# Spreading routing coefficients: two chunks at a time, one in each row half of the array

## The chip, the cores and the metric

The kernel runs on one core of one Trainium2 chip. The metric is the device time of one execution in microseconds; the median of several runs counts. PE (TensorE) does matmuls, DVE (VectorE) and ACT (ScalarE) work element by element and can read the matmuls' accumulators (PSUM), POOL (GpSimd) works on SBUF, and SP (SyncE) issues DMAs. Each engine takes its instructions in the order in which the program gives them, and the engines wait for each other by semaphores.

## The reference, cut to what matters

The reference is a stack of four layers on 16 batches of 128 rows with 128 features: an attention with a geometric bias, a quantized feed-forward layer, a second attention-like layer (an mLSTM), and a mixture of experts. The change is in the last, with some preparation for it in the third:

```python
x_flat = x.reshape(T, h)                                   # x normalised
shared_out = silu(x @ shared_gate_w) * (x @ shared_up_w) @ shared_down_w
router_probs = softmax(x_flat @ router_w)                  # 16 experts
topk_probs, topk_idx = top_k(router_probs, 2)
coeff = einsum('tk,tke->te', topk_probs, one_hot(topk_idx, 16))
for g, u, d, c in experts:                                 # F = 64 each
    acc += (silu(x_flat @ g) * (x_flat @ u)) @ d * c[:, None]
out = x + acc + shared_out
```

Every row has a coefficient for each of the 16 experts, zero for all but two of them. The kernel runs all experts on all rows and multiplies by the coefficient before the down product.

## The kernel before, in words

**The last stage (`moe_phase`).** The 16 batches are taken in 4 tiles of 4 batches (512 columns), and the 16 experts with 64 hidden features each in 8 chunks of two experts (128 hidden features): 32 chunks, counted by n, with `t, e = divmod(n, 8)`. Operands are split in fp16 high and low parts, so that each product is three matmuls (`PARTS`). For a chunk, TensorE makes the gate product into psEG and the up product into psEU (`routed`, 6 matmuls of 512 columns). ScalarE makes silu of psEG (`gate`, into act_g), VectorE multiplies it with psEU (`prod`) and then with psEC, in which the coefficients stand spread over hidden features and rows (`inter`). ScalarE writes inter in fp16 (`high`), POOL writes the remainder in fp16 (`low`), and TensorE makes the down product into psEY (`routed_down`, 12 matmuls of 128 columns, three chunks later: `LAG = 3`). psEG, psEU and psEC have two buffers each (`BANKS = 2`), the tiles in SBUF four (`RING = 4`). A shared expert is a ninth chunk of each tile (`shared`, `shared_down`).

**The coefficients.** VectorE finds the two best experts of each row and writes the coefficients as a sum of three bf16 parts into coef3 (`NSPLIT = 3`, lines 2235 to 2238: three casts, two subtractions between them). TensorE transposes coef3 by batches (`turn_coefficients`), into parts of psEY that are not in use yet; there 3 x 16 = 48 rows (`K3`) hold part and expert, and the columns are the rows of x. ScalarE copies that to coefT (`coefT_out`). `coefficients(n)` is one matmul of 512 columns per chunk: a constant matrix `spread` of zeros and ones (48 rows with something in them, 128 columns for each chunk) times coefT. It runs over the full height of the array, 128 rows; coefT is zeroed beforehand, so that the rows beyond 48 add nothing. TensorE's order in the loop is, for each n: `routed(n)`, `coefficients(n)`, `routed_down(n - 3)`. `coefficients(n)` waits until inter of chunk n - 2 has been read out of the same buffer (`inter_ready`, n - 1).

**The stage before (`mlstm_phase`, loop from line 1816).** It goes over the 16 batches b, with two groups g each. TensorE makes `exponents(b)` (L1874 full height; L1882 six rows), `scores(b)` (L1894, 48 rows in either half of the array) and `values(b - 2)` (L1904). ScalarE makes decays and the fp16 high part of cmat, VectorE the products in between, and POOL the low part of cmat (L1857), for which `values` waits. At batches 2, 4, 6, 8 and 10 (`made_at`) POOL also makes constants for the last stage (`routing_constants`): order_i and a zeroed spread at 2; a zeroed coefT (L1843) and desc at 4; an affine_select over spread (L1848) at 6, 8 and 10, each of which writes ones for one of the three parts. The semaphore moe_const tells the last stage that desc (1) and spread (2) are there.

**Other products with fewer rows.** In the first layer's loop `maxima` (L881) makes eight bf16 matmuls with 64 rows and 128 columns, in turn in the upper and the lower half of the array, into two banks. The products ahead of them (L895) and behind (L900) use the full height.

Of the kernel before, what the change touches and what calls it, by code (L numbers as in the profile page):

```python
# [16 lines left out]
P = 128  # L17
# [34 lines left out]
def after(eng, sem, value):  # L52

    if isinstance(value, int) and value <= 0:
        return
    eng.wait_ge(sem, value)
# [41 lines left out]
def build(nc, T, out, stage):  # L98
    ctx = ExitStack()
    with ctx:  # L100
        def sb(name, shape, dt=F32, where=ctx):
# [41 lines left out]
            moe_hi=ctx.enter_context(nc.semaphore("moe_hi")),  # L143
            moe_lo=ctx.enter_context(nc.semaphore("moe_lo")),
            moe_const=ctx.enter_context(nc.semaphore("moe_const")),
            q_ready=ctx.enter_context(nc.semaphore("ffn_q_ready")),
        )
        for_attention = ExitStack()
# [1153 lines left out]
def layernorm_all(v, steps, count, order, dve, first, bnst, mv, rstd, eps=LN_EPS):  # L1302

    aggregate(v, order, mv, bnst, range(first, B))
    order.sync()
    v.tensor_scalar(rstd[:], mv[:, :, 1], eps, None, ALU.add).then_inc(steps["asked"], 1)
    dve.wait_ge(steps["given"], count)
    order.then(v.reciprocal(rstd[:], rstd[:]))
    v.scalar_tensor_tensor(out=steps["shift"][:], in0=mv[:, :, 0], scalar=-1.0, in1=rstd[:], op0=ALU.mult,
                           op1=ALU.mult).then_inc(steps["shift_ready"], 1)  # L1310
# [296 lines left out]
def mlstm_phase(nc, T, sb, scope, x_sb, ctx_sb, ctxT2, ident, identb, bnst, mv, rstd, steps, later, ahead):  # L1607
# [208 lines left out]
    with ExitStack() as loop, nc.Block() as block:  # L1816
# [12 lines left out]
        @block.gpsimd  # L1829
        def _(pool):  # L1830
            order = steps["pool"].on(pool)
            made_at = (2, 4, 6, 8, 10)
            order.add(nc.gpsimd.tensor_tensor(v2[:, 1, :, :, 0:HW1], ctx_sb[:].rearrange("p b (h e) -> p b h e", h=H1),
                                              v2[:, 0, :, :, 0:HW1], ALU.subtract))

            def routing_constants(b):

                spread, order_i = later["spread"], later["order_i"]
                if b == made_at[0]:
                    order.add(nc.gpsimd.iota(order_i[:], pattern=[[-1, E1]], base=E1, channel_multiplier=0))  # L1840
                    order.add(nc.gpsimd.memset(spread[:], 0.0))
                if b == made_at[1]:
                    order.add(nc.gpsimd.memset(later["coefT"][:], 0.0))  # L1843
                    order.sync()
                    nc.gpsimd.tensor_copy(later["desc"][:], order_i[:]).then_inc(later["moe_const"], 1)
                if b in made_at[2:]:
                    part = made_at.index(b) - 2
                    order.then(nc.gpsimd.affine_select(out=spread[:], in_=spread[:], compare_op=ALU.not_equal,  # L1848
                                                       fill=1.0, base=-E1 * part,
                                                       pattern=[[-2, EC], [-1, 2], [0, FX]], channel_multiplier=1))  # L1850
                if b == made_at[-1]:
                    pool.sem_inc(later["moe_const"], 1)

            for b in range(B):
                for g in range(G):
                    pool.wait_ge(chi_ready, G * b + g + 1)
                    nc.gpsimd.tensor_tensor(cmat2[:, b % 3, 1, g], cmat[:, b % 2, g], cmat2[:, b % 3, 0, g],  # L1857
                                            ALU.subtract).then_inc(clo_ready, 1)
                routing_constants(b)
            for t in range(4):  # L1860
                bs = slice(4 * t, 4 * t + 4)
                pool.wait_ge(y_ready, t + 1)
                nc.gpsimd.tensor_tensor(x_sb[:, bs], x_sb[:, bs], xn[:, bs], ALU.add).then_inc(x_ready, 1)
# [163 lines left out]
def moe_phase(nc, sb, scope, x_sb, ident, identb, bnst, mv, rstd, steps, later, out):  # L2027
# [25 lines left out]
    key = sb("key", [P, B, E1], F32, scope)  # L2053
    pick = sb("pick", [P, 2, B, E1], F32, scope)
    rest = sb("rest", [P, B, E1], F32, scope)
    coef3 = sb("coef3", [P, B, NSPLIT, E1], BF16, scope)
    act_g = sb("act_g", [P, RING, TG * P], F32, scope)
    prod = sb("prod", [P, RING, TG * P], F32, scope)
    inter = sb("inter", [P, RING, TG * P], F32, scope)
# [24 lines left out]

    def coef_bank(t):

        return flat(psY[1 - t % 2][:]).bitcast(BF16)[0:K3, TG * P * (t // 2):TG * P * (t // 2) + TG * P]

    def downs(n):

# [3 lines left out]
    def flat(a):  # L2094
        return a.rearrange("p b d -> p (b d)")

    with nc.Block() as block:
# [38 lines left out]
        def _(act):  # L2136
# [20 lines left out]

            def coefT_out(t):
                act.wait_ge(coef_psum, t + 1)
                nc.scalar.copy(flat(coefT[0:K3, TG * t:TG * t + TG]), coef_bank(t)).then_inc(coefT_ready, 1)  # L2160

            def gate(n):
                act.wait_ge(gu_psum, NT + n + 1)
# [30 lines left out]
        def _(dve):  # L2194
            v = nc.vector
            order = steps["dve"].on(dve)
            layernorm_all(v, steps, 5, order, dve, B - TG, bnst, mv, rstd)
            for t in range(NT):
                dve_normalises(v, steps, t, xn, x_sb, mv, rstd)
# [12 lines left out]
            order.then(v.tensor_tensor(rest[:], psR, over(best), ALU.subtract))  # L2212
            dve.sem_inc(shifted, 1)

            dve.wait_ge(const_ready, 2)
            for k in range(2):
                if k:
                    order.then(v.scalar_tensor_tensor(out=key[:].rearrange("p b e -> p (b e)"),
# [14 lines left out]
            order.then(v.reciprocal(best[:], best[:]))  # L2233
            order.then(v.tensor_tensor(prob[:], prob[:], over(best), ALU.mult))
            for part in range(NSPLIT):
                order.then(v.tensor_copy(coef3[:, :, part], prob[:]))
                if part < NSPLIT - 1:
                    order.then(v.tensor_tensor(prob[:], prob[:], coef3[:, :, part], ALU.subtract))
            v.engine_nop().then_inc(coef_ready, 1)

            def residual(t):
# [25 lines left out]
        def _(pe):  # L2267
# [50 lines left out]
            def coefficients(n):  # L2318

                t, e = divmod(n, EC)  # L2320
                if e == 0:
                    pe.wait_ge(coefT_ready, t + 1)
                after(pe, inter_ready, n - BANKS + 1)
                mm_(psC[n % BANKS][:], spread[:, e].rearrange("k a f -> k (a f)"), coefT[:, TG * t:TG * t + TG],  # L2324
                    start=True, stop=True).then_inc(c_psum, 1)

            def routed_down(n):
                t, e = divmod(n, EC)
                if e == 0:
                    after(pe, y_ready, t - 1)  # L2330
                pe.wait_ge(lo_ready, n + 1)
                down(t, e, inter2[:, n % RING], t == NT - 1 and e == 0, e == EC - 1)

            def turn_coefficients(t):
                for j in range(TG):
                    mm = nc.tensor.transpose(coef_bank(t)[:, P * j:P * j + P],
                                             coef3[:, TG * t + j].rearrange("p k e -> p (k e)"), identb[:])
                mm.then_inc(coef_psum, 1)

            for t in range(NT):  # L2340
# [3 lines left out]
            pe.wait_ge(coef_ready, 1)  # L2344
            turn_coefficients(0)
            turn_coefficients(1)
            pe.wait_ge(const_ready, 2)
            for n in range(BANKS):
                coefficients(n)
            for t in (2, 3):  # L2350
                pe.wait_ge(coefT_ready, t - 1)
                turn_coefficients(t)
            for n in range(EC * NT):
                if n >= BANKS:
                    routed(n)
                    coefficients(n)
                if n >= LAG:
                    if (n - LAG) % EC == 0 and n - LAG < EC * (NT - 1):
                        shared_down((n - LAG) // EC)
                    routed_down(n - LAG)  # L2360
            for n in range(EC * NT - LAG, EC * NT):
                if n == EC * NT - 2:
                    shared_down(NT - 1)
                routed_down(n)
# [28 lines left out]
```

## Time and profile before

| what | value |
|---|---|
| median of 3 runs | 563.91 us (563.46 to 566.45) |
| span of the profiled execution | 563.5 us (the page gives no other time of that execution) |
| TensorE busy | 457.3 us (81%), 5685 matmuls |
| VectorE busy | 424.2 us (75%) |
| ScalarE busy | 379.5 us (67%) |
| POOL busy | 229.6 us (41%) |
| mean granted TensorE clock | 0.852 of 2.4 GHz |

Busy shares are means over stages with different limits, so each stage is read by itself. Times in the rows are from the start of the span. A matmul's duration in a row is that of one matmul through the pipeline; what a row of matmuls costs is seen from the starts of the rows that follow. The loop of the last stage runs from about 488.6 to 555.8 us, its head (normalisation, router, shared expert, first two chunks) from 467.9 us, and the loop of the stage before from about 404 to 453 us.

### The profile page before, as it was taken

What the parts mean: (1) busy time and instruction counts of PE and PEld (TensorE: products, weight loads), DVE (VectorE), ACT (ScalarE), POOL (GpSimd) and SP (SyncE); (2) the same over time, 40 slices, a digit from 0 to 9 for tenths busy, and PEclk for the clock granted to TensorE, in tenths of its full rate; (3) what the DMA queues carried; (4) which work ended last, traced back from release to release, by engine and by line L of the source; (5) the groups of instructions that cost most, each with busy time, mean ns of one, the idle gap of its engine ahead of it and who ended that gap; (6) DMA issues with size and microseconds to landing.
All of it is one profiled execution on the core that took longest, in us unless ns stands there. A gap on an engine that the chain in (4) does not pass through costs nothing. (4 is left out here: it accounts for less than half of the span.)

```text
span 563.5 us, 15069 instructions
## 1 busy us (share of the span) xinstructions
PE 457.3 (81%) x5685; PEld 342.1 (61%) x5685; DVE 424.2 (75%) x1003; ACT 379.5 (67%) x704; POOL 229.6 (41%) x213
## 2 busy tenths in 40 slices
PE   6257789999999999999999967464497804999997
PEld 5245577887878888788887763143254503466665
DVE  7976768887787887877887759875389787866665
ACT  4575577787888878887787447865397713855453
POOL 3640444324242441423324214012699940366562
PEclk9558989999999999999999996575555555999999
DMA  9202400000000000000000006003200000000001
GB/s 224 82 0 69 99 2 2 2 3 0 0 0 0 0 2 2 1 0 0 0 0 1 2 2 100 14 2 86 41 2 2 3 0 1 1 1 20 20 1 39
DMA packets 19239, 11.67 MB, mean 21 GB/s; under 512 B 10064, under 2 KB 17128, under 8 KB 19192
## 3 DMA queue, kind: packets, MB, share of 16 engines
q1 hardware_dynamic: 18220, 10.07, 8.0%
q0 software_dynamic: 384, 0.60, 0.5%
q8 instruction: 30, 0.49, 0.4%
q10 hardware_dynamic: 588, 0.36, 0.2%
q14 instruction: 17, 0.14, 0.1%
HBM read 6.64 MB, written 1.05 MB: 14 GB/s over the span
## 5 line engine op out<-in xcount | busy, mean ns | idle before, releaser
L824 POOL TENSOR_TENSOR gprob<-gprob 128x512 f16<-128x512 f32 x64 | 74.8, 1169 | 139.5 <-ACT gprob L1045 139.4
L1141 DVE SCALAR_TENSOR_TENSOR gprob<-psG,prob 128x512 f32<-128x512 f32 x64 | 44.0, 687 | 19.5 <-ACT prob L1079 13.2
L1045 ACT CAST gprob<-gprob 128x512 f16<-128x512 f32 x64 | 39.6, 619 | 23.7 <-DVE gprob L1141 23.6
L903 PEld LDWEIGHTS psG<-kron,emb 128*128 128x128 f16 x768 | 48.7, 98 | 9.2
L903 PE MATMUL psG<-kron,emb 128*128 128x128 f16 x768 | 53.8, 220 | 0.0
L1134 DVE TENSOR_REDUCE negmax<-psM 128x4 bf16<-128x512 f32 x64 | 43.6, 682 | 11.6 <-PE psM L881 11.6
L2120 POOL TENSOR_TENSOR inter<-inter 128x512 f16<-128x512 f32 x30 | 34.7, 1159 | 23.7 <-ACT inter L2172 23.7
L1079 ACT ACTIVATE prob<-psS 128x512 f32<-128x512 f32 x64 | 34.6, 592 | 13.0 <-PE psS L895 12.9
L1027 ACT ACTIVATE qT<-aux,biasT 128x128 f32<-128x128 f32 x128 | 36.5, 368 | 8.0 <-PE aux L859 8.0
L891 PE MATMUL psS<-qT,kT 64*128 64x128 f32 x512 | 37.2, 284 | 5.7 <-ACT qT L1027 4.0
L2165 ACT ACTIVATE act_g<-psEG 128x512 f32<-128x512 f32 x32 | 19.1, 597 | 30.7 <-PE psEU L2287 30.2
L1857 POOL TENSOR_TENSOR cmat<-cmat 128x512 f16<-128x512 f32 x32 | 38.4, 1229 | 2.2 <-ACT cmat L1932 1.9
L2250 DVE TENSOR_TENSOR prod<-act_g,psEU 128x512 f32<-128x512 f32 x32 | 22.0, 687 | 22.7 <-ACT act_g L2165 22.6
L818 POOL TENSOR_TENSOR emb<-wave,emb 128x512 f16<-128x512 f32 x15 | 17.4, 1159 | 51.6 <-ACT emb L1071 51.6
L891 PEld LDWEIGHTS psS<-qT,kT 64*128 64x128 f32 x512 | 31.3, 187 | 9.7 <-issue 4.0
L912 PE MATMUL psV<-vx,gprob 128*128 128x65 f16 x768 | 34.2, 194 | 0.0
L1158 DVE TENSOR_TENSOR kT<-aux,biasT 128x512 f32<-128x512 f32 x32 | 22.0, 688 | 14.2 <-PE aux L859 14.2
L859 PE MATMUL aux<-xT,wT 128*128 (+1 forms) x384 | 28.6, 224 | 4.8 <-PEq L325 2.7
L1958 DVE SCALAR_TENSOR_TENSOR cmat<-psMS,decay 128x512 f32<-128x512 f32 x32 | 20.7, 684 | 15.5 <-ACT decay L1927 15.0
L925 PE MATMUL aux<-woT,attT 128*128 128x128 f32 x240 | 30.8, 281 | 1.6
L925 PEld LDWEIGHTS aux<-woT,attT 128*128 128x128 f32 x240 | 27.9, 191 | 4.0 <-DVE kT L1158 4.0
L1151 DVE TENSOR_TENSOR att<-psV,rsum 128x256 f32<-128x256 f32 x64 | 27.1, 424 | 3.9
(366 smaller groups left out, 1206.7 us busy)
## 6 DMA issues: line engine op xcount, KB each, us to landing
kS<-ctxT SPq DMA_DIRECT2D x24, 64.0 KB, 2.3
out_dram<-x_sb SPq DMA_DIRECT2D x4, 256.0 KB, 2.3
qS<-qT SPq DMA_DIRECT2D x12, 64.0 KB, 3.0
raw<-in_L_xattn_Wq_dram SPq DMA_DIRECT2D x1, 512.0 KB, 9.8
raw<-in_L_xattn_Wk_dram SPq DMA_DIRECT2D x1, 512.0 KB, 7.5
raw<-in_L_xattn_Wv_dram SPq DMA_DIRECT2D x1, 512.0 KB, 7.7
raw<-in_L_xattn_Wo_dram SPq DMA_DIRECT2D x1, 512.0 KB, 7.2
w<-in_L_ffn_w_dram SPq DMA_DIRECT2D x2, 256.0 KB, 2.8
```

The lines of the kernel that those rows point to most:

```text
L824: nc.gpsimd.tensor_tensor(gprob2[:, u % 2, 1], gprob[:, u % 2], gprob2[:, u % 2, 0], ALU.subtract).then_inc(gplo_ready, 1)
L891: mm_(psS[odd][:, j], kT[rows_of(h), par, h // 2], qT[rows_of(h), par, h // 2], start=(j == 0), stop=False, skip_group_check=True)
L903: mm = mm_(psG[:, :, GN * g:GN * g + GN], emb2[:, par, e_part, g], unit(kron2[:, w_part], u), start=False, stop=(g == NG - 1 and e_part == ...
L912: mm = mm_(v[:, j * (DK + 1):(j + 1) * (DK + 1)], gprob2[:, u % 2, p_part, j], vx2[:, par, v_part, h], start=(j == 0 and p_part + v_part = ...
L925: mm = mm_(bank[:, 0], attT[:, c], woT[:, c], start=(c == 0), stop=(c == CH - 1))
L1027: ins = nc.scalar.activation(qT[:, par, c], aux[frm][:, j], ACT.Identity, bias=biasT[:, c:c + 1])
L1045: nc.scalar.copy(gprob2[:, u % 2, 0], gprob[:, u % 2]).then_inc(gphi_ready, 1)
L1079: nc.scalar.activation(prob[:, u % 2], psS[u % 2][:], ACT.Exp, scale=DK ** -0.5 / W_UP ** 2).then_inc(prob_ready, 1)
L1134: v.tensor_reduce(negmax[:, u % 2], psM[u % 2][:], AX.X, ALU.max, negate=True).then_inc(negmax_ready, 1)
L1141: v.scalar_tensor_tensor(out=flat(gprob[:, u % 2]), in0=flat(psG[:]), scalar=1e-6 * G_UP, in1=flat(prob[:, u % 2]), op0=ALU.max, op1=ALU.m ...
L1857: nc.gpsimd.tensor_tensor(cmat2[:, b % 3, 1, g], cmat[:, b % 2, g], cmat2[:, b % 3, 0, g], ALU.subtract).then_inc(clo_ready, 1)
L2120: nc.gpsimd.tensor_tensor(inter2[:, ring, 1], inter[:, ring], inter2[:, ring, 0], ALU.subtract).then_inc(lo_ready, 1)
```

## The change

The 48 rows of the coefficients are there twice, in rows 0 to 47 and in rows 64 to 111, in coefT and in spread alike. Two chunks' products, n and n + 1, are then two matmuls of 48 rows behind each other, one in the upper and one in the lower half of the array, each into its own psEC buffer.

For this coef3 gets 2 x (3 + 1) parts of 16 columns; the three casts on VectorE write both copies at once, and the fourth part is zeroed by a VectorE memset at the head of the last stage. The transposes give 128 rows, and ScalarE copies all 128, so that the zeroing of coefT on POOL is left out. The second copy of spread is made by a DMA of 48 rows, issued by POOL after the last affine_select, with a semaphore of its own (spread_in). In TensorE's loop the pair is made at every second n only, behind `routed_down(n - 3)`, and it waits for inter of chunk n - 1.

```diff
                 if b == made_at[1]:
-                    order.add(nc.gpsimd.memset(later["coefT"][:], 0.0))
                     order.sync()
                     nc.gpsimd.tensor_copy(later["desc"][:], order_i[:]).then_inc(later["moe_const"], 1)
...
                 if b == made_at[-1]:
-                    pool.sem_inc(later["moe_const"], 1)
+                    order.sync()
+                    pool.dma_start(spread[P // 2:P // 2 + NSPLIT * E1], spread[0:NSPLIT * E1]
+                                   ).then_inc(later["spread_in"], 16)
...
-    coef3 = sb("coef3", [P, B, NSPLIT, E1], BF16, scope)
+    coef3 = sb("coef3", [P, B, 2, NSPLIT + 1, E1], BF16, scope)
...
-        return flat(psY[1 - t % 2][:]).bitcast(BF16)[0:K3, TG * P * (t // 2):TG * P * (t // 2) + TG * P]
+        return flat(psY[1 - t % 2][:]).bitcast(BF16)[:, TG * P * (t // 2):TG * P * (t // 2) + TG * P]
...
-                nc.scalar.copy(flat(coefT[0:K3, TG * t:TG * t + TG]), coef_bank(t)).then_inc(coefT_ready, 1)
+                nc.scalar.copy(flat(coefT[:, TG * t:TG * t + TG]), coef_bank(t)).then_inc(coefT_ready, 1)
...
             order = steps["dve"].on(dve)
+            order.add(v.memset(coef3[:, :, :, NSPLIT], 0.0))
             layernorm_all(v, steps, 5, order, dve, B - TG, bnst, mv, rstd)
...
-            dve.wait_ge(const_ready, 2)
+            dve.wait_ge(const_ready, 1)
...
             for part in range(NSPLIT):
-                order.then(v.tensor_copy(coef3[:, :, part], prob[:]))
+                order.then(v.tensor_copy(coef3[:, :, :, part], prob[:].unsqueeze(2).to_broadcast([P, B, 2, E1])))
                 if part < NSPLIT - 1:
-                    order.then(v.tensor_tensor(prob[:], prob[:], coef3[:, :, part], ALU.subtract))
+                    order.then(v.tensor_tensor(prob[:], prob[:], coef3[:, :, 0, part], ALU.subtract))
...
-                after(pe, inter_ready, n - BANKS + 1)
-                mm_(psC[n % BANKS][:], spread[:, e].rearrange("k a f -> k (a f)"), coefT[:, TG * t:TG * t + TG],
-                    start=True, stop=True).then_inc(c_psum, 1)
+                after(pe, inter_ready, n)
+                for z in range(BANKS):
+                    rows = slice(z * P // 2, z * P // 2 + K3)
+                    mm_(psC[(n + z) % BANKS][:], spread[rows, e + z].rearrange("k a f -> k (a f)"),
+                        coefT[rows, TG * t:TG * t + TG], start=True, stop=True).then_inc(c_psum, 1)
...
-                                             coef3[:, TG * t + j].rearrange("p k e -> p (k e)"), identb[:])
+                                             coef3[:, TG * t + j].rearrange("p z k e -> p (z k e)"), identb[:])
...
-            pe.wait_ge(const_ready, 2)
-            for n in range(BANKS):
-                coefficients(n)
+            pe.wait_ge(const_ready, 1)
+            pe.wait_ge(later["spread_in"], 16)
+            coefficients(0)
...
             for n in range(EC * NT):
                 if n >= BANKS:
                     routed(n)
-                    coefficients(n)
                 if n >= LAG:
                     if (n - LAG) % EC == 0 and n - LAG < EC * (NT - 1):
                         shared_down((n - LAG) // EC)
                     routed_down(n - LAG)
+                if n >= BANKS and n % BANKS == 0:
+                    coefficients(n)
```

## Rows read from the trace of the kernel before

**Rows 1.** Busy time by stages: from:to, length, then each engine's busy us (instructions), clock.

```profile
413.00:450.00 37.00, 31.56 (x501) 17.24 (x498) 32.12 (x53) 29.02 (x61) 36.51 (x30) 0.50 0.01 2
...
467.90:488.60 20.70, 14.98 (x108) 8.19 (x109) 15.95 (x46) 13.18 (x24) 1.12 (x1) 0.71 0.00 1
488.60:555.80 67.20, 67.18 (x592) 41.91 (x593) 43.32 (x64) 36.42 (x67) 42.69 (x38) 1.00 0.05 13
```

**Rows 2.** Chain of waits, one chunk of the last stage: start us, us, what.

```profile
505.14 0.65 PE psEG L2287 x3
505.78 0.65 PE psEU L2287 x3
506.43 0.22 PE psEC L2324
506.65 0.67 PE psEY L2294 x12
```

**Rows 3.** Timeline of one chunk in the loop: start us, us, engine, line, operation.

```profile
506.27 0.38 PE L2324 MATMUL psEC<-coefT,spread 128*128 128x512 bf16 x1
...
506.47 0.60 ACT L2165 ACTIVATE act_g<-psEG 128x512 f32<-128x512 f32 x1 [1.08 <-PE psEU L2287]
...
507.10 0.69 DVE L2250 TENSOR_TENSOR prod<-act_g,psEU 128x512 f32<-128x512 f32 x1 [0.77 <-ACT act_g L2165]
...
507.82 0.69 DVE L2257 TENSOR_TENSOR inter<-prod,psEC 128x512 f32<-128x512 f32 x1
```

**Rows 4.** Timeline of TensorE in the first layer, around products with 64 rows.

```profile
76.83 0.62 PE L895 MATMUL psS<-identb,negmax 128*128 128x128 bf16 x8
77.38 0.40 PE L881 MATMUL psM<-kT,qT 64*128 64x128 bf16 x8
77.71 0.39 PE L900 MATMUL psG<-spun,spin 128*128 128x512 f16 x1
```

**Rows 5.** Timeline of POOL in the stage before the last.

```profile
418.96 1.80 POOL L1843 MEMSET coefT<- 128x2048 bf16 x1
...
440.81 9.11 POOL L1857 TENSOR_TENSOR cmat<-cmat 128x512 f16<-128x512 f32 x8 [0.18 <-POOL spread L1848]
450.17 2.31 POOL L1857 TENSOR_TENSOR cmat<-cmat 128x512 f16<-128x512 f32 x2 [0.25 <-ACT cmat L1932]
```

**Rows 6.** Waits of TensorE there (total, times, longest), and two in the timeline.

```profile
PE psMN L1904 <- POOL cmat L1857: 7.2, 8, 1.8
...
423.35 0.81 PE L1904 MATMUL psMN<-v,cmat 128*128 128x17 f16 x24 [1.11 <-POOL cmat L1857]
...
443.19 0.81 PE L1904 MATMUL psMN<-v,cmat 128*128 128x17 f16 x24 [0.46 <-POOL cmat L1857]
```

**Rows 7.** Timeline of POOL: DMA issues, one with 128 rows, eight with 16.

```profile
3.99 0.58 POOL L431 DMA_DIRECT2D bo_in<-in_L_xattn_bo_dram  x1
...
388.26 3.95 POOL L1345 DMA_DIRECT2D qS<-qT  x8 [8.67 <-DVE qT L1751]
```

**Rows 8.** Timeline of VectorE: two memsets.

```profile
383.68 0.17 DVE L1747 MEMSET zeros<- 128x128 f32 x1
383.82 0.17 DVE L1748 MEMSET ones<- 128x128 f32 x1
```

**Rows 9.** Groups by line: busy us, mean ns of one, idle time before.

```profile
L2236 DVE CAST coef<-prob 128x256 bf16<-128x256 f32 x3 | 0.9, 294 | 0.1
...
L2002 DVE TENSOR_SCALAR factor<-factor 128x128 f32<-128x128 f32 x1 | 0.2, 226 | 0.0
```

**Rows 10.** Timeline: head of the last stage, and the first transposes of coefficients.

```profile
467.93 0.38 DVE L1299 BATCH_NORM_AGGREGATE mv<-bnst 128x2 f32<-128x6 f32 x4 [0.32 <-PEq L1816]
...
487.45 0.46 PEld L2336 LDWEIGHTS psEY<-identb,coef 128*48 128x48 bf16 x8 [0.58 <-DVEq L2239]
```

**Rows 11.** Timeline: filling of the loop, chunks 1 and 2.

```profile
490.78 0.69 DVE L2257 TENSOR_TENSOR inter<-prod,psEC 128x512 f32<-128x512 f32 x1
...
491.00 0.38 PE L2324 MATMUL psEC<-coefT,spread 128*128 128x512 bf16 x1
```

More of the change, by code:

```diff
@@ L145, in build @@
             moe_const=ctx.enter_context(nc.semaphore("moe_const")),
+            spread_in=ctx.enter_context(nc.semaphore("moe_spread_in")),
             q_ready=ctx.enter_context(nc.semaphore("ffn_q_ready")),
```

## The prediction

> **What bounds the kernel now.** I read the page first, then the table by stages, then the chain of waits through the last stage, then the timelines around the places that the diff touches. Three stretches matter. In the loop of the last stage TensorE is the bound: from 488.6 to 555.8 us it is busy 67.18 of 67.20 us at the full granted clock, and the next engine is far from that [rows 1]. The chain of waits runs through TensorE there without a gap; one chunk is 0.65 + 0.65 us of gate and up products, 0.22 us for the product that spreads the coefficients, and 0.67 us for 12 down products of 128 columns (0.056 us each): 2.19 us [rows 2]. At the head of that stage (467.9 to 488.6 us) TensorE is busy 14.98 of 20.70 us and waits in turn for VectorE and ScalarE [rows 1], so that what is added to VectorE there is exposed. In the stage before, POOL is the engine with work left over: eight of its cmat instructions follow each other for 9.11 us, and TensorE waits for POOL 8 times, 7.2 us in all [rows 5, 6].
>
> **The change part by part.** There are four terms, each against the profiled execution (span 563.5 us). The page gives that execution no other time. The median of the three runs, 563.91 us, is 0.4 us above the span, and I carry that offset over unchanged.
>
> *1. POOL in the stage before.* The zeroing of coefT goes: 1.80 us on POOL at 418.96 us [rows 5]. A DMA issue comes, behind the third affine_select at batch 10. The synchronisation put ahead of it costs nothing, because that instruction already waits for itself. Issues from POOL took 3.95 / 8 = 0.49 us with 16 rows and 0.58 us with 128 rows [rows 7]; 48 rows lie between, and I take 0.55. Behind the issue on POOL stand the cmat instructions of batch 11, and for those TensorE waited 0.46 us at 443.19 us [rows 6]. So the issue is exposed, as the memset was: from 423.35 us on TensorE's waits for POOL show that it always had room to come earlier (1.11 us in the first of them alone [rows 6]). Behind 443.19 us TensorE runs on its own, and POOL is idle only 0.25 us before its last two instructions [rows 5], so an earlier batch 11 ends the stage earlier by the same amount. Term: -1.80 + 0.55 = -1.25 us. Bounds: -1.80 + 0.49 = -1.3 if all arrives, and 0 if POOL's lead is lost to other work in between. The waits that could be saved between 423.35 and 443.19 us are larger than the lead, so I stay near the first. The landing of the DMA, near 445 us, is 40 us before its use.
>
> *2. VectorE's new memset of coef3.* It stands ahead of the first instruction of the stage, which started as soon as the barrier let it (0.32 us of idle time, put down to the barrier), and everything up to the transposes hangs on that instruction [rows 10]. It writes 512 elements in each partition. The nearest rows are two fp32 memsets of 128 elements, 0.14 us from start to start [rows 8]. At that rate 512 elements take 4 x 0.14 = 0.56 us. The trace has no bf16 memset on VectorE; half of that if two 16-bit elements go at a time, and at least the 0.14 of a row: 0.14 to 0.56. I take 0.54, since POOL's bf16 memset of 2048 elements, at 0.88 ns for one, shows no such gain either [rows 5]. The Trainium skill, "VectorE: DVE Perf Modes", section "Zero memsets can be issued as uint32", says that a memset takes a cycle for each element whatever its type, and half as many for bf16 if it is issued as 32-bit words; by the second reading this term would be 0.28 and the sum 0.26 us lower. No run here shows which it is.
>
> *3. Coefficients made twice.* Three casts write 512 elements where they wrote 256. One of 256 takes 0.294 us now, and a one-source fp32 instruction of 128 took 0.226 [rows 9], so 128 more elements cost 0.068 and 256 more cost 0.135: 3 x 0.135 = +0.40 us. If the repeated source takes that speed away, the rate doubles and a base of 0.16 + 512 x 1.04 ns = 0.69 gives 3 x 0.40 = +1.2. The lower bound is 0.2, half of the first. I take 0.40. TensorE's weight load had waited 0.58 us for the end of this chain [rows 10], so it is exposed. The two subtractions between the casts, ScalarE's copies of 512 columns (128 partitions for 48) and the transposes (128 columns for 48 as weights) keep their number of elements along the free dimension, and I cost them at nothing. 0.1 us in either direction is the bound, since ScalarE and TensorE wait for each other there.
>
> *4. The loop.* Before, 31 coefficient products stand between 488.6 us and the last up product (the 32nd lies behind it and off the path): 31 x 0.216 = 6.70 us. Now there are 16 pairs. Two products in different row halves do run beside each other in this trace: eight bf16 products with 64 rows and 128 columns (L881) take 0.33 us to the start of the next full-height product [rows 4], where eight in a row would take 8 x 0.056 = 0.45. But 0.33 is four pairs (0.22) and 0.10 more, and eight full-height products ahead of them take 0.55 for 0.45 [rows 4]. So going from full height to halves costs about 0.10 us, and going back costs about as much. Around every pair stand full-height products, so a pair costs 0.22 + 2 x 0.095 = 0.41 where two products cost 0.43. The first pair stands behind a wait anyway and pays the way back alone: 0.31. Sum: 0.31 + 15 x 0.41 = 6.46, -0.24 us. Bounds for a pair: 0.22 (no cost of going over) and 0.63 (no overlap and both ways).
>
> The skill is divided here. "TensorE: Matmul & The Clock Gate", Part 3, section "Measured speedup vs the span model", prices a pack at the time of one product and some 4 ns for each further tile, with no cost of going over; by it a pair would be 0.22. "TensorEngine Tiling (Array Packing)", section "Key Properties", says that changing the tiling mode drains the engine. The rows side with the second.
>
> The wait also changes: a pair waits for inter of the chunk before, where a product waited for the one before that. Queued behind it on TensorE are the next chunk's products, and so ScalarE and VectorE. In the steady loop inter ends 508.51 - 506.27 = 2.24 us behind the end of its chunk's products [rows 3]. TensorE meanwhile does down (0.67), the next chunk's products (1.30) and down (0.67), 2.64 us: 0.40 us of room, no stall. In the filling there are no down products yet. TensorE reaches the second pair at 491.00 us, and inter of chunk 1 ends at 490.78 + 0.69 = 491.47 [rows 11], 0.05 more for the semaphore: a stall of 0.52, in which the 0.095 of going over is hidden: +0.42 us. Term: -0.24 + 0.42 = +0.2 us.
>
> Sum: -1.25 + 0.54 + 0.40 + 0.2 = -0.1 us: a span of 563.4, and 563.8 us for the runs.
>
> **The rivals.** *A, the halves are free:* going over costs nothing where weights and products of one half only are loaded. Then term 4 is 15 x 0.19 = 2.9 us better: 560.9 us. That is the span model named above. For it: pairs overlap wholly within a run of them. Against it: the 0.10 us in [rows 4], both ways. *B, the new wait decides:* if inter comes more than 0.40 us later than now, behind the uneven spacing of chunks (2.38 and 1.97 us in turn) for instance, each pair stalls. One more VectorE instruction of 0.69 us in the way [rows 3] is 15 x (0.69 - 0.40) = +4.4 us: 568.2 us. Against it: over the loop's 31 chunks ScalarE works 36.42 / 31 = 1.2 and VectorE 43.32 / 31 = 1.4 us for each [rows 1], under the shorter of the two spacings. *C, POOL's lead goes nowhere:* term 1 is 0 because VectorE or the issue takes it back: 565.0 us. For it: POOL (36.51 of 37 us) and VectorE (32.12) are both close to full there [rows 1]. *D, the pair does not overlap* with 512 columns and two banks: 15 x 0.21 = +3.2, 567.0 us. *E, VectorE slow in term 3:* +0.8, 564.6 us.
>
> **How the numbers follow.** About 0.5% (2.8 us) is what a measurement of this kernel can tell from no change. Forecast 0.68, A 0.05, B 0.08, C 0.12, D 0.03, E 0.04. A alone is faster by over 0.5%: 0.05. B and D are slower by over 0.5%: 0.11. The rest, 0.84, is the same. Range 561.9 to 566.2 us: down to term 2 at 0.14 and term 4 with half of the way over saved (-0.4 - 1.5), up to C and E together with 0.4 for the rest (1.2 + 0.8). A, B and D stay outside, with 0.16.
>
> **What would show it.** Right: the last stage's chain has pairs of psEC products 4 ns or so apart, each pair taking about 0.41 us, no stall before a pair but the second, and a loop as long as before within 0.5 us; the first VectorE instruction of the stage a memset of about half a microsecond; casts of 0.43 us; POOL without the memset and the stage before some 1.2 us shorter. Wrong: idle time on TensorE before every pair put down to VectorE's inter (B), pairs of 0.22 (A) or 0.63 us (D), or an unchanged length of the stage before (C).

## The result, and the profile after

The changed kernel takes 566.57 us (median of 12 runs, 565.25 to 568.91) and the kernel before 565.09 us (12 runs, 563.46 to 567.71): a ratio of 1.003 with a 95% interval of 1.0015 to 1.0044, some 1.5 us slower. The forecast was 563.8 us, no difference that can be told, and the range ended at 566.2. The sum said -0.1 us against the kernel before, so it was 1.6 us off. The other 1.2 us of the miss are the starting value: the prediction went by the median of three runs, 563.91 us, and twelve give 565.09.

The two profiled executions differ by 0.88 us in span (564.42 against 563.54). Measured between the same instructions of both traces:

| stretch | before | after | difference |
|---|---|---|---|
| start of the span to VectorE's first cmat product in the stage before | 404.27 | 402.76 | -1.51 |
| from there to TensorE's last `values` product | 48.91 | 49.99 | +1.08 |
| to the first BN_AGGR of the last stage | 14.75 | 15.02 | +0.27 |
| head: to the first psEC product | 20.69 | 21.44 | +0.75 |
| loop: to ScalarE's last `gate` | 67.17 | 67.44 | +0.27 |
| rest | 7.75 | 7.77 | +0.02 |

The first line lies ahead of all that the change touches; in the profiles of the kernels below that are the same up to there (e1, e2, e5, e6, e9, e10, e11) it lies between 401.73 and 405.76 us. The others add up to +2.4 us in this pair of executions.

By stages, the answer to [rows 1] (from:to, length, then PE, PEld, DVE, ACT and POOL busy us with their instructions, granted clock, DMA share, GB/s):

```profile
402.70:452.80 50.10, 42.26 (x654) 23.19 (x653) 42.32 (x66) 37.30 (x79) 44.86 (x40) 0.50 0.02 4
467.58:489.20 21.62, 15.86 (x108) 8.57 (x109) 16.48 (x47) 13.28 (x24) 1.27 (x1) 0.66 0.00 1
489.20:556.60 67.40, 67.08 (x595) 40.47 (x596) 43.34 (x64) 36.24 (x66) 42.88 (x37) 1.00 0.05 13
```

The loop of the stage before, in the kernel before, for comparison with the first of these lines:

```profile
404.20:453.20 49.00, 41.80 (x654) 22.99 (x653) 39.76 (x66) 37.83 (x79) 45.98 (x40) 0.50 0.01 2
```

TensorE is still the bound of the last loop. In the stage before, POOL got work off its hands (45.98 us busy, then 44.86), and this stage is longer nonetheless, with VectorE busier (39.76, then 42.32). The timeline of POOL there, after, answers to [rows 5]:

```profile
435.84 1.22 POOL L1848 TENSOR_SCALAR_AFFINE_SELECT spread<-spread 128x1024 bf16<-128x1024 bf16 x1
437.63 0.56 POOL L1853 DMA_DIRECT2D spread<-spread  x1 [0.57 <-POOL spread L1848]
438.21 4.48 POOL L1859 TENSOR_TENSOR cmat<-cmat 128x512 f16<-128x512 f32 x4
444.46 2.27 POOL L1859 TENSOR_TENSOR cmat<-cmat 128x512 f16<-128x512 f32 x2 [1.76 <-ACT cmat L1934]
```

Here are VectorE, ScalarE and TensorE over the same stretch:

```profile
437.87 4.97 DVE L1967 TENSOR_TENSOR square<-num 128x128 f32<-128x128 f32 x1
...
443.05 1.27 DVE L1960 SCALAR_TENSOR_TENSOR cmat<-psMS,decay 128x512 f32<-128x512 f32 x2
...
443.76 1.22 ACT L1934 CAST cmat<-cmat 128x512 f16<-128x512 f32 x2 [4.00 <-DVE cmat L1960]
...
443.79 0.61 PE L1896 MATMUL psMS<-qS,kS 48*128 48x128 f16 x8 [1.03 <-DVE cmat L1960]
```

A `square` of 128 x 128 elements starts while POOL issues the DMA and lasts 4.97 us: it ends 0.15 us after POOL's four cmat instructions behind the issue are through (438.21 + 4.48 = 442.69). The longest of the other 15 took 1.17 us, and the longest before 1.27. VectorE's cmat products stand behind it; ScalarE waits 4.00 us for them, TensorE 1.03, and then POOL itself 1.76. What POOL gained, it lost again waiting for engines that had waited for it.

The rows of after that answer to the other terms are these. First the head's new memset and what stands behind it [rows 10], the casts by line [rows 9], and the first weight load of the transposes with ScalarE's last instructions ahead of the loop [rows 10]:

```profile
467.58 0.27 DVE L2199 MEMSET coef<- 128x256 uint32 x1 [0.41 <-PEq L1817]
467.77 0.32 DVE L1300 BATCH_NORM_AGGREGATE mv<-bnst 128x2 f32<-128x6 f32 x4
...
L2239 DVE CAST coef<-prob 128x512 bf16<-128x512 f32 x3 | 1.3, 426 | 0.1
...
487.63 0.60 PEld L2341 LDWEIGHTS psEY<-identb,coef 128*128 128x128 bf16 x8 [0.16 <-DVEq L2242]
...
487.99 0.60 ACT L2167 ACTIVATE act_g<-psEG 128x512 f32<-128x512 f32 x1 [0.74 <-PE psEU L2290]
488.49 1.07 ACT L2162 COPY coefT<-psEY 128x512 bf16<-128x512 bf16 x2
```

Then the filling, to [rows 11]: inter of chunk 1 and the second pair.

```profile
491.02 0.69 DVE L2260 TENSOR_TENSOR inter<-prod,psEC 128x512 f32<-128x512 f32 x1
...
491.76 0.39 PE L2329 MATMUL psEC<-coefT,spread 48*128 48x512 bf16 x2 [0.31 <-DVE inter L2260]
```

And the chain of waits over two chunks of the loop, to [rows 2]:

```profile
505.57 0.32 PE psEC L2329 x2
505.90 0.75 PE psEG L2290 x3
506.65 0.65 PE psEU L2290 x3
507.30 0.67 PE psEY L2297 x12
507.97 0.65 PE psEG L2290 x3
508.62 0.65 PE psEU L2290 x3
509.26 0.67 PE psEY L2297 x12
509.93 0.32 PE psEC L2329 x2
```

A pair takes 0.32 us and makes the gate products behind it 0.10 longer: 0.42. Two chunks take 509.93 - 505.57 = 4.36 us, where two of 2.19 were 4.38.

### The profile page after: what moved, and what is told of

Read it like the earlier page. It is cut to its first block and busy times, and to the rows that moved or that the text cites. A ratio compares the mean times of both kernels' runs of the same rounds, so it can differ in the third digit from the quotient of the medians.

```text
span 564.4 us, 15070 instructions
## 1 busy us (share of the span) xinstructions
PE 457.5 (81%) x5685; PEld 340.4 (60%) x5685; DVE 427.3 (76%) x1004; ACT 378.6 (67%) x704; POOL 228.1 (40%) x213
## 5 line engine op out<-in xcount | busy, mean ns | idle before, releaser
L2290 PE MATMUL psEG<-xTe,moe_w 128*128 128x512 f16 x108 | 30.7, 394 | 0.0
```

Source lines behind the costliest of these rows:

```text
L2290: mm = mm_(banks[bank][:], w2[:, kind, w_part, e], xT2[:, x_part, TG * t:TG * t + TG], start=(w_part + x_part == 0), stop=(w_part == 1))
```

## The experiments

Two questions: what took back POOL's gain (theory P: VectorE and POOL share a way to SBUF, and the DMA issue lets POOL's next four instructions go without VectorE), and what a pair of row halves is worth (theory D: going from full height to halves and back costs what the overlap saves). "Loop of the stage before" and "last loop" are measured as in the table above. The kernel before ran beside each group: 564.67 us for e1 to e4, 564.54 for e5 to e8, 564.34 for e9 to e11.

**e1: SP issues the DMA.**

```diff
-                    order.sync()
-                    pool.dma_start(spread[P // 2:...], spread[0:NSPLIT * E1]).then_inc(later["spread_in"], 16)
+                    pool.sem_inc(later["moe_const"], 1)
...
+            sp.wait_ge(later["moe_const"], 2)
+            sp.dma_start(spread[P // 2:...], spread[0:NSPLIT * E1]).then_inc(later["spread_in"], 16)
```

> The changed kernel, but the DMA that copies spread is issued by SP, told by a semaphore that POOL raises. Theory P (port): in the changed kernel VectorE's product square (L1967) took 4.97 us, because it asked for its two SBUF operands while POOL issued the DMA, and got them only when POOL's next four instructions were through; the issue on POOL is what costs. Then no square takes over 1.5 us here, the loop of the stage before is about 1.8 us shorter than before (it was 1.1 us longer in the changed kernel), and the time is 2.5 to 3 us below the changed kernel's, 0.5 to 1.5 us below before. Rival theory S (shift): taking the 1.8 us memset out moves POOL's work against VectorE's, and the long wait follows from that alone; then a square of 4 to 5 us is still there and the time stays within 1 us of the changed kernel's.

Measured: 563.43 us against 564.67, ratio 0.9966 (0.9949 to 0.9984). The loop of the stage before takes 46.85 us and the last loop 67.44. Around the same place the affine_select has six cmat instructions right behind it, and the square there takes 0.67 us:

```profile
438.45 1.21 POOL L1848 TENSOR_SCALAR_AFFINE_SELECT spread<-spread 128x1024 bf16<-128x1024 bf16 x1
439.85 6.83 POOL L1857 TENSOR_TENSOR cmat<-cmat 128x512 f16<-128x512 f32 x6 [0.18 <-POOL spread L1848]
...
440.49 0.67 DVE L1972 TENSOR_TENSOR square<-num 128x128 f32<-128x128 f32 x1
```

The same bytes moved by another issuer cost nothing that this trace shows, so it is the issue on POOL: 49.99 - 46.85 = 3.14 us.

**e2: the kernel before with POOL's DMA issue alone.**

```diff
-                    pool.sem_inc(later["moe_const"], 1)
+                    order.sync()
+                    pool.dma_start(spread[P // 2:...], spread[0:NSPLIT * E1]).then_inc(later["spread_in"], 16)
...
```

> The kernel before with one thing added: POOL issues the DMA that copies spread after the third affine_select, and TensorE waits for it before the first spreading product (the copied rows meet zeros in coefT, so nothing is computed from them). Memset of coefT and all else as before. Theory P: a square of 3 to 5 us behind the issue, the stage before 2 to 4 us longer, time 2 to 4 us above before. Theory S: only the issue itself, 0.55 us, and no square above 1.5 us; time 0 to 1 us above before.

Measured: 567.80 us, ratio 1.0056 (1.0032 to 1.0080); loop of the stage before 52.08 us, +3.17. The memset of coefT is still in its place here, so the long square does not come from taking it out (theory S). It is there again, with the same shape around it:

```profile
439.26 0.56 POOL L1854 DMA_DIRECT2D spread<-spread  x1 [0.57 <-POOL spread L1849]
439.84 4.48 POOL L1860 TENSOR_TENSOR cmat<-cmat 128x512 f16<-128x512 f32 x4
...
439.43 5.06 DVE L1968 TENSOR_TENSOR square<-num 128x128 f32<-128x128 f32 x1
```

**e3: the kernel before, the zeroing of coefT moved** from POOL's loop to the preparation of that stage.

```diff
-                    order.add(nc.gpsimd.memset(later["coefT"][:], 0.0))
...
+            order.add(g.memset(later["coefT"][:], 0.0))
             pool.wait_ge(qlo_ready, 4)
```

> The kernel before, but the memset of coefT stands in the preparation of the stage before, where POOL is idle for 8.7 us. No DMA is added. Theory P: no long square, the loop of the stage before 1.5 to 1.9 us shorter, time 1.5 to 1.9 us below before. Theory S: a square of 4 to 5 us appears without a DMA, and the time is within 1 us of before or above it.

Measured: 563.90 us, ratio 0.998 (0.9963 to 0.9997); loop of the stage before 46.85 us, -2.06. No square lasts over 1.23 us. So the memset alone was worth a little more than its 1.80 us in that loop. The whole gained only 0.77 us, less than the 1.5 to 1.9 expected: in its new place the memset stands beside a VectorE instruction of the preparation (L1306), which takes 1.67 us where it took 0.17, and what else took back the rest no run separates.

**e4: the kernel before, all of POOL's constants moved** to the same place (iota, two memsets, cast, three affine_selects).

> The kernel before, but all of POOL's constants for the last stage (iota, both memsets, desc, three affine_selects: 7.7 us in the trace before) stand in that idle time in the preparation. TensorE's waits for POOL in the middle of the loop (0.28, 1.11, 0.58, 0.82, 1.59, 0.46 us: 4.8 us) should go; what is left is TensorE's own pace of 2.68 us a batch and VectorE's moe_w instructions, which still share SBUF with POOL. Theory P: 3 to 4.8 us below before. Theory S: long squares take 2 us or more of that back.

Measured: 566.58 us, ratio 1.0037 (1.0017 to 1.0056). The loop of the stage before is shorter by 2.95 us (45.96), but it starts at 408.18 us where it started at 404.27: VectorE's instructions of the preparation now run beside POOL's constants. One that took 0.17 us takes 2.65 while POOL's two memsets (1.80 and 0.95) run:

```profile
379.00 1.80 POOL L1699 MEMSET coefT<- 128x2048 bf16 x1
380.75 0.95 POOL L1700 MEMSET spread<- 128x1024 bf16 x1
...
379.07 2.65 DVE L1306 TENSOR_SCALAR rstd<-mv 128x16 f32<-128x16 f32 x1
```

Neither expectation for the total held. The place was ill chosen: there, too, VectorE is held beside POOL's work, and all that follows waits for VectorE. The 2.65 us end with the second of two POOL memsets in a row, without any DMA; the twelve instructions behind (L1319) take 4.83 us in all where they took 3.17.

**e5: the pairs over the full height.** No DMA; the lower half of spread stays zero.

```diff
-                    rows = slice(z * P // 2, z * P // 2 + K3)
-                    mm_(psC[(n + z) % BANKS][:], spread[rows, e + z]...., coefT[rows, ...],
+                    mm_(psC[(n + z) % BANKS][:], spread[:, e + z]...., coefT[:, ...],
...
```

> Edit: the changed kernel with the pairs kept in place and order, but each product over all 128 rows; the lower half of spread stays zero, so no DMA is issued, and moe_const tells of spread as before. Theory D (going from full height to halves and back costs what the overlap saves): a pair costs 2 x 0.216 = 0.43 us where the halves cost 0.42, so the last loop (first psEC product to last gate) is 67.5 to 67.9 us against 67.44 in the changed kernel; without the DMA the loop of the stage before is 46.9 us, as in e1, and the whole as e1, ratio 0.996 to 0.999. Rival O (the halves save 0.2 us in each pair and the new wait eats it): the last loop grows by 16 x 0.2 = 3.2 to 70.6 us, ratio about 1.002.

Measured: 564.01 us, ratio 0.9993 (0.9978 to 1.0008); last loop 67.71 us, loop of the stage before 46.86. In the chain of waits a pair costs 0.43 us, and the products behind it their usual 0.65:

```profile
502.68 0.43 PE psEC L2325 x2
503.11 0.65 PE psEG L2287 x3
```

The row halves save 67.71 - 67.44 = 0.27 us over 16 pairs, and not the 3.2 us of rival O. Theory D holds for the loop; the ratio for the whole, 0.9993, is just above the 0.996 to 0.999 expected.

**e6: the kernel before, single products of 48 rows.**

```diff
-                mm_(psC[n % BANKS][:], spread[:, e]...., coefT[:, TG * t:TG * t + TG],
+                mm_(psC[n % BANKS][:], spread[0:K3, e]...., coefT[0:K3, TG * t:TG * t + TG],
```

> Edit: the kernel before, each coefficient product over rows 0 to 47 instead of all 128, alone and in the old order. Theory D: 31 products each pay the way over and back, 2 x 0.093 us: the last loop grows by 5.8 us to about 72.8, ratio 1.010. Rival O: fewer rows cost nothing, the last loop stays at 67.0 to 67.2 us, ratio 1.000.

Measured: 570.04 us, ratio 1.0108 (1.0086 to 1.0131); last loop 73.23 us, +6.06, or 6.06 / 31 = 0.20 us for each product. The chain shows it as 0.32 for 0.22 and 0.78 for 0.67 in the products behind:

```profile
502.33 0.65 PE psEU L2287 x3
502.97 0.32 PE psEC L2324
503.29 0.78 PE psEY L2294 x12
```

**e7: the kernel before, POOL's constants in the feed-forward layer**, behind its last memset there, where it then waited 25 us.

```diff
             nc.gpsimd.memset(ahead["rowX"][:], 1.0).then_inc(ahead["rows_set"], 1)
+            order.add(nc.gpsimd.iota(later["order_i"][:], ...))
+            order.add(nc.gpsimd.memset(later["coefT"][:], 0.0))
+            order.then(nc.gpsimd.memset(later["spread"][:], 0.0))
+            ...                                   # cast into desc, three affine_selects, semaphore
...
-                routing_constants(b)
```

> Edit: the kernel before, POOL's constants for the last stage (iota, both memsets, cast, three affine_selects) made behind its two memsets in the feed-forward layer, where POOL then waits about 25 us, instead of in the loop of the stage before. Theory P (POOL's work beside VectorE's two-operand instructions is what costs): the loop of the stage before is 46.0 us, as in e4 (before: 48.9), and the preparation of that stage keeps its length, since nothing is added there: 3 us less in all, ratio 0.995. Rival: VectorE in the feed-forward layer is held as it was in e4's preparation, and gives back up to 4 us: ratio 1.000 to 1.003.

Measured: 562.57 us against 564.54, ratio 0.9952 (0.9937 to 0.9968): the fastest kernel of this study. The loop of the stage before takes 45.99 us and starts as early as it did (404.09). VectorE's squares, by line, in the kernel before, the changed one and e7:

```profile
L1965 DVE TENSOR_TENSOR square<-num 128x128 f32<-128x128 f32 x16 | 11.5, 719 | 1.0 <-ACT num L1936 1.0
```

```profile
L1967 DVE TENSOR_TENSOR square<-num 128x128 f32<-128x128 f32 x16 | 15.0, 935 | 1.0 <-ACT num L1938 1.0
```

```profile
L1955 DVE TENSOR_TENSOR square<-num 128x128 f32<-128x128 f32 x16 | 7.0, 439 | 1.0 <-ACT num L1926 1.0
```

With POOL less crowded the same 16 instructions take 7.0 us instead of 11.5. Of the 2.92 us saved in that loop, 1.10 are given back in the head of the last stage (20.69 to 21.79 us), of which below.

**e8: e7 and the pairs**, the DMA issued by SP as in e1.

> Edit: e7 and all of the change, with the second copy of spread issued by SP in the loop of the stage before, as in e1, and no memset of coefT. Theory D: the pairs give nothing and their stall and VectorE's head cost up to 0.9: e7 plus 0.2 to 0.9 us, ratio 0.996 to 0.997, last loop 67.4 us. Rival O: with POOL out of the way the pairs show a gain, e8 is faster than e7 by 1 us or more.

Measured: 563.30 us, ratio 0.9978 (0.9964 to 0.9992), 0.7 us above e7; last loop 67.44 us against 67.17 in e7. With POOL out of the way the pairs give no gain; the ratio is a little above the 0.996 to 0.997 expected.

**e9: POOL issues the DMA behind its last cmat instruction** (batch 15).

```diff
-                if b == made_at[-1]:
+                if b == B - 1:
                     order.sync()
```

> Edit: the changed kernel, POOL still issues the DMA, but behind its last cmat instruction (batch 15) instead of at batch 10. Theory P (what costs is that POOL's next four cmat instructions run with VectorE's square locked out): no cmat instruction is left behind the issue, so no square is longer than 1.3 us and the loop of the stage before is 46.9 us, as in e1 (49.99 in the changed kernel); ratio 0.996 to 0.999. Rival F (the issue on POOL holds VectorE for some 5 us wherever it stands): a VectorE instruction beside it lasts about 5 us, and the stage before ends 2 to 4 us later than in e1; ratio 1.001 to 1.004.

Measured: 564.26 us, ratio 0.9981 (0.9958 to 1.0003). The loop takes 46.74 us and no square lasts over 1.24. The issue of 0.56 us in its new place, and the next square behind it:

```profile
448.88 2.32 POOL L1859 TENSOR_TENSOR cmat<-cmat 128x512 f16<-128x512 f32 x2 [0.23 <-ACT cmat L1934]
451.15 0.56 POOL L1853 DMA_DIRECT2D spread<-spread  x1
...
452.41 0.29 DVE L1967 TENSOR_TENSOR square<-num 128x128 f32<-128x128 f32 x1 [0.74 <-ACT num L1938]
```

This square starts 0.70 us after the end of the issue, while the transfer is still under way (it lands 2.19 us after the start of the issue), and takes 0.29 us: the 5 us of rival F are not there. No square starts during the issue itself. For that the kernel before has two VectorE rows, at its start, each with two operands in SBUF. One starts during the issue of 3.99 us [rows 7] and one during the issue ahead of it (3.48 to 4.00); only issues and memsets stand behind those on POOL:

```profile
3.89 0.19 DVE L477 TENSOR_TENSOR place<-box 128x32 f32<-128x32 f32 x1 [1.02 <-DMA box<-in_fside_BxSx_dram]
4.00 0.18 DVE L478 TENSOR_TENSOR place<-box 128x32 f32<-128x32 f32 x1
```

So the issue alone, with no cmat instructions right behind it, holds nobody in these traces.

**e10: e1 with POOL's synchronisation kept.**

```diff
+                    order.sync()
                     pool.sem_inc(later["moe_const"], 1)
```

> Edit: e1 (SP issues the DMA) with the synchronisation that stood ahead of POOL's issue kept: POOL waits for its own affine_select at batch 10 and then goes on. Theory P (the issue on POOL is what locks VectorE out): squares at most 1.3 us, loop of the stage before 46.9 to 47.3 us. Rival W (POOL's pause alone lets its next four instructions get ahead of VectorE): a square of about 5 us, loop 49.5 to 50 us.

Measured: loop 46.87 us, longest square 1.23: the pause does nothing. The whole took 565.57 us, ratio 1.0005 (0.9988 to 1.0022), where e1 had 0.9966; no stretch of the two traces differs by that much. Part of it goes with the clock: five of e1's twelve executions had a mean granted clock of 0.859 or 0.860 and spans of 559.3 to 560.9 us, and none of e10's ten had (0.854 or 0.857, 561.3 to 564.2 us). The rest stays open.

**e11: e1, and POOL issues one row** (2 KB) at batch 10 that nothing uses.

```diff
+                    order.sync()
+                    pool.dma_start(spread[P // 2 + NSPLIT * E1:P // 2 + NSPLIT * E1 + 1], spread[0:1]).then_inc(later["one_in"], 16)
                     pool.sem_inc(later["moe_const"], 1)
...
```

> Edit: e1 (SP issues the DMA of 48 rows), and at batch 10 POOL issues a DMA of one row (2 KB) that nothing uses. Theory P in the form that the issue itself decides: a square of about 5 us as in the changed kernel, loop of the stage before about 50 us. Rival R (it goes by the rows that POOL issues, or by the bytes that move): the square stays at 1.3 us or below, loop 46.9 to 47.5 us.

Measured: 567.22 us, ratio 1.0044 (1.0019 to 1.0068); loop 49.97 us. One row does all that 48 did, so it goes neither by rows nor by bytes (rival R):

```profile
438.09 0.54 POOL L1854 DMA_DIRECT2D spread<-spread  x1 [0.57 <-POOL spread L1849]
438.65 4.49 POOL L1860 TENSOR_TENSOR cmat<-cmat 128x512 f16<-128x512 f32 x4
...
438.34 4.96 DVE L1975 TENSOR_TENSOR square<-num 128x128 f32<-128x128 f32 x1
```

## Why the prediction was wrong, point by point

**The starting value (563.91 us, offset 0.4).** The prediction set the span of one execution (563.5 us) against the median of three others. In every run for which both are on record the time is 1.7 to 1.8 us above the span of the same execution (566.17 and 564.4 for the profiled one of the changed kernel). With that offset the same sum gives some 565.1 us, and a range of the same width ends near 567.5, above the 566.57 measured. That changes the size of the miss and not its cause: the sum said that the change costs nothing, and it costs 1.5 us. The step that failed is term 1. That 0.5% is the least that can be told from no change was wrong too: the interval here, 1.0015 to 1.0044, leaves out 1.

**Term 1 failed (-1.25, measured +1.08).** "A DMA issue comes ... I take 0.55": POOL's own time was right (0.56 us) and the price wrong. By e1, e2, e9, e10 and e11 the issue costs 3.1 to 3.3 us at that place, whatever its rows, because four cmat instructions stand right behind it and VectorE's square ends only when they are through (0.15 or 0.16 us later in all three traces). The memset's part was right in kind (-1.80 said, -2.06 in e3): -2.06 + 3.15 = +1.09. The bounds of this term, -1.3 and 0, took POOL's issue as time of POOL alone. Rival C named the place and that VectorE might take the lead back, but ended at 0: it had no mechanism by which the issue costs more than it lasts. The Trainium skill, "SBUF — State Buffer", section "Who interferes with whom", says that a VectorE instruction with two inputs in SBUF contends with a POOL instruction that reads SBUF for a shared pair of ports, an exclusive lock, and that the one which issues first holds the pair for its whole instruction while the other is blocked. The other squares beside POOL's work agree: 0.27 us at best and 1.27 at most, never longer by more than one cmat instruction (1.14 us). The 4.97 us are four such instructions, which goes beyond that rule, and here the measurement decides. It does not take a DMA to lose to more than one: in e4 a VectorE instruction lasted until two memsets in a row were through. Of all VectorE instructions in the 13 traces only five last over 1.2 us longer than the shortest of their operation and shape: the three long squares (changed kernel, e2, e11) and L1306 in e3 and e4. Why VectorE gets no turn between these POOL instructions, as it does elsewhere in the same loop, no run shows.

**Term 2 (+0.54, measured +0.19).** The memset runs as 256 words of uint32 and takes 0.27 us, and BN_AGGR follows 0.19 us after its start. (The stretch up to BN_AGGR grew by 0.27: there are 0.09 us more of idle time ahead of the memset.) POOL's bf16 memset was the wrong row to go by. The Trainium skill, "VectorE: DVE Perf Modes", section "Zero memsets can be issued as uint32", says that a zero memset of 16-bit elements can be issued as half as many 32-bit words. The trace agrees, with 256 words for 512 elements, and the estimate by it, 0.28 us, was nearer than 0.54.

**Term 3 (+0.40, its size right, its place not).** The casts take 0.426 us each, as worked out, but they no longer set the end of the head: the weight load of the transposes waits 0.16 us for them, where it had waited 0.58 [rows 10]. The granted clock stays at 0.50 longer: in the changed kernel to about 482.2 us, 5.81 us after the router's first matmul, with TensorE busy 9.66 of the 14.62 us until then; in the kernel before 3.39 us after it, with TensorE busy 7.24 of 12.10 us. The head by stretches, first of the kernel before up to the rise, then of the changed kernel, then of e7, whose last stage is that of the kernel before:

```profile
467.90:480.00 12.10, 7.24 (x69) 5.02 (x70) 8.44 (x28) 6.36 (x12) 0.00 (x0) 0.50 0.01 1
```

```profile
467.58:482.20 14.62, 9.66 (x75) 5.92 (x76) 10.82 (x34) 8.26 (x14) 0.00 (x0) 0.50 0.00 1
482.30:489.20 6.90, 6.10 (x34) 2.65 (x33) 5.56 (x14) 5.02 (x10) 1.27 (x1) 1.00 0.00 1
```

```profile
464.80:479.90 15.10, 10.24 (x76) 6.07 (x77) 11.24 (x34) 8.26 (x14) 0.00 (x0) 0.50 0.00 1
480.00:486.60 6.60, 5.94 (x33) 2.42 (x32) 4.61 (x13) 5.00 (x10) 1.27 (x1) 1.00 0.00 0
```

At half the clock (1.2 GHz) the gate and up products of the first two chunks end after VectorE's coefficients do (the transposes start at 487.79 us, the last cast ends at 487.52), and the next in line is ScalarE's `gate`. From the router's first matmul to the first psEC product, heads without the change take 11.97 us (clock up after 3.39, before), 12.65 (5.11, e4) and 13.09 (6.44, e7); with it 12.67 (5.56, e1), 12.79 (5.81, after) and 13.04 (6.31, e8). Those with the change lie on the line through the others or up to 0.1 us under it: the doubled casts cost nothing in these executions, and the 0.75 us of the head are mostly the clock. That the clock's rise moves by such amounts was not among the terms. e7 shows the same from the other side: its head begins 3.1 us earlier than before, the clock rises at the same moment of the span (480.0 us), and over a third of the gain is gone. Counted from the router's first matmul, the rise comes after 5.5 to 6.3 us in all seven kernels with the change, and after 3.3 to 4.1 in four of the six without it; but e4 and e7, without it, have 5.1 and 6.4. So whether the later rise in the changed kernel is a consequence of the change is not shown.

**Term 4 (+0.2, measured +0.27).** Right by its parts: pairs of 0.42 us (0.41 said), one stall at the second pair, none at the others. The stall is 0.47 us from the due start to the start (490.64 + 0.65 to 491.76) where 0.52 were said; the row above shows 0.31 of it as idle time. The loops without the change took 67.17 us (before, e7) or 66.95 (e2, e3, e4), those with it 67.44. e5 and e6 show why: the way to halves and back is 0.20 us, paid once for a pair and in e6 for each product. Of the two pages of the Trainium skill that the prediction set against each other, the measurement sides with "TensorEngine Tiling (Array Packing)", section "Key Properties", by which a change of the tiling mode drains the engine: a pair among full-height products is 0.42 us and not the 0.22 of the span model.

**The rivals.** A (halves are free), B (the new wait stalls every pair) and D (no overlap) are refuted by the chain above. E's casts are not slow. C came nearest in place and was 1.1 us short in term 1.

**What is left** is row halves that are worth 0.27 us in 67, a new order around them that costs 0.54 (67.71 us in e5 against 67.17; 0.76 against the 66.95 of e2 to e4), a good by-product in the stage before (-2.06, had without the rest in e3), and one DMA issue in the wrong place on POOL's queue (+3.15).

## What to carry to other kernels

On POOL, a DMA issue is priced by what stands right behind it there and by which engine is held meanwhile, not by its own duration: here it cost nothing behind POOL's last cmat instruction (e9) or on SP (e1). Whether it costs as much at another place with cmat instructions behind it, no run shows. Before packing small products into row halves, count the changes between full height and halves: a pair among full-height products paid 0.20 us for them and saved 0.22. An engine that is short of time is relieved first by moving what needs no data of the stage into a pause elsewhere (e7), once the pause is one in which the engine beside it is not held (as in e4).

## What the runs showed that was not expected

- One DMA issue on POOL, of 48 rows or of one, makes a VectorE instruction of 0.27 to 1.27 us last 4.96 to 5.06 us when four cmat instructions stand right behind it. With none behind it, a square 0.70 us after the issue takes 0.29 us (e9).
- POOL's memsets hold even a VectorE instruction of 16 elements: 1.67 us for 0.17 beside one memset (e3), 2.65 beside two (e4).
- The moment at which TensorE's clock rises from 1.2 to 2.4 GHz in the head moved by 3 us against the work between the profiled executions of these kernels, and was worth up to 1.1 us of the head.
